# The order of the maxima pair and the score pair in each half of a unit of attention

### What does this kernel compute?

```python
scores = jnp.einsum('bhqd,bhkd->bhqk', q, k) * scale      # layer 0: also causal
scores = scores.at[:, :, 0, -1].set(NEG)                  # layer 1 only
scores = scores.at[:, :, -1, 0].set(NEG)
weights = jax.nn.softmax(scores, axis=-1)
out = jnp.einsum('bhqk,bhkd->bhqd', weights, v)
```

### Which lines change?

In each half of a step the entries `A` come first and the entry `S` behind them; before, `S` came first. Nothing else of the list changes: the order of the entries `A` among themselves and against all other kinds stays. The lists that ScalarE and VectorE pick from it are the same as before, since ScalarE does nothing for `A` and VectorE nothing for `S`.

```diff
             for s in range(min(after), NU + 1):
                 pairs = [("A", (u, x)) for u in scans.get(s, []) for x in range(1 if narrow_scan(*us[u]) else 2)]
                 for x in range(2):
+                    seq += pairs[(x * len(pairs) + 1) // 2:((x + 1) * len(pairs) + 1) // 2]
                     if (s, x) in score_use:
                         seq.append(("S", (s, x)))
-                    seq += pairs[(x * len(pairs) + 1) // 2:((x + 1) * len(pairs) + 1) // 2]
                     if -6 <= s < 0:
                         seq.append(("warm", 2))
                     if 0 < s <= NU:
```

### What did one profiled run look like?

The page is one execution under the profiler, slowest core; times in us unless marked ns, Lnnn a source line. Parts: engine busy times, 40 slices in busy tenths (PEclk is TensorE's granted clock), DMA queues, the critical chain, the costliest instruction groups (busy, mean ns, idle before and its releaser), DMA issues.

```text
span 993.2 us, 22982 instructions
## 1 busy us (share of the span) xinstructions
PE 882.4 (89%) x9127; PEld 444.7 (45%) x9127; DVE 760.5 (77%) x1156; ACT 653.6 (66%) x1285; POOL 394.4 (40%) x607
## 2 busy tenths in 40 slices
PE   8999899999778889987978778979989999999985
PEld 6777777778533344433653222326322222222233
DVE  4676676856597778887577598866889999999855
ACT  2556556566336777875446558765777888998982
POOL 3765767778442642236254112433341112111240
PEclk9999999999999999998998899989999999999999
DMA  8000000200401144012310710032106000100000
GB/s 303 1 2 1 1 2 1 76 1 2 153 16 28 47 143 123 22 58 69 120 54 6 201 40 23 12 105 92 53 2 205 21 21 21 37 4 2 5 23 22
DMA packets 49599, 52.53 MB, mean 53 GB/s; under 512 B 9067, under 2 KB 40811, under 8 KB 49333
## 3 DMA queue, kind: packets, MB, share of 16 engines
q1 hardware_dynamic: 45204, 48.12, 15.7%
q0 software_dynamic: 4288, 2.94, 1.1%
HBM read 32.37 MB, written 19.68 MB: 52 GB/s over the span
## 4 chain that ended last, share of the span: by engine, by line
PE 36%; DVE 26%; POOL 17%; issue 11%; ACT 7%; DMA 2%; another core or an unknown queue 1%; DVEq 0%; POOLq 0%; ACTq 0%; SPq 0%
DVE arena L1997 18%; PE banks L1659 11%; PE banks L1624 8%; PE banks L1544 5%; ACT arena L1817 4%; POOL arena L383 3%; PE banks L1734 2%; PE banks L1742 2%; POOL arena L899 2%; POOL arena L898 2%; DMA arena<-arena 2%; POOL arena L881 1%; POOL arena L903 1%; POOL arena L386 1%; PE banks L1682 1%
## 5 line engine op out<-in xcount | busy, mean ns | idle before, releaser
L1997 DVE TENSOR_REDUCE arena<-banks 128x2 f32<-128x1024 f32 (+1 forms) x384 | 441.3, 1198 | 58.2 <-PE banks L1544 27.5
L1817 ACT ACTIVATE arena<-banks 128x512 f32<-128x512 f32 (+1 forms) x768 | 409.6, 588 | 113.0 <-PE banks L1624 78.6
L1659 PE MATMUL banks<-arena 128*9 128x256 f32 (+1 forms) x3328 | 252.3, 382 | 5.8 <-ACT arena L1830 3.9
L1624 PE MATMUL banks<-arena 61*128 61x512 bf16 (+4 forms) x896 | 166.3, 371 | 32.4 <-ACT arena L1817 20.1
L1544 PE MATMUL banks<-arena 56*128 56x512 bf16 (+3 forms) x896 | 164.0, 369 | 26.4 <-DVE arena L1997 22.0
L1624 PEld LDWEIGHTS banks<-arena 61*128 61x128 bf16 (+1 forms) x896 | 44.1, 93 | 191.2 <-ACT arena L1817 157.8
L1400 POOL CAST arena<-arena 16x128 bf16<-16x128 f32 x32 | 9.0, 282 | 291.4 <-ACT arena L1885 283.0
L1659 PEld LDWEIGHTS banks<-arena 128*9 128x9 f32 x3328 | 53.1, 89 | 133.5 <-issue 81.2
L1544 PEld LDWEIGHTS banks<-arena 56*128 56x128 bf16 x896 | 45.0, 95 | 51.8 <-DVE arena L1997 41.9
L383 POOL TENSOR_TENSOR arena<-arena 128x8 f32<-128x8 f32 (+1 forms) x35 | 51.3, 1467 | 30.3 <-DVE arena L2161 27.9
L1410 POOL DMA_DIRECT2D arena<-arena x96 | 55.2, 579 | 10.7 <-POOL arena L1403 9.2
(11 more groups left out here) (243 smaller groups left out, 1434.7 us busy)
## 6 DMA issues: line engine op xcount, KB each, us to landing
arena<-k_products SPq DMA_DIRECT2D x32, 224.0 KB
arena<-q_products SPq DMA_DIRECT2D x64, 112.0 KB
arena<-e_w SPq DMA_DIRECT2D x22, 256.0 KB
q_products<-arena SPq DMA_DIRECT2D x12, 384.0 KB, 3.3
k_products<-arena SPq DMA_DIRECT2D x12, 384.0 KB, 3.7
arena<-arena POOLq DMA_DIRECT2D x96, 4.0 KB, 1.8
sorted_rows<-c_pads SPq DMA_DIRECT2D x2, 709.5 KB, 8.7
q_products<-arena SPq DMA_DIRECT2D x4, 288.0 KB, 4.1
```

The lines of the kernel that those rows point to most:

```text
L1624: ins = nc.tensor.matmul(bank(S_BANK + (use + par) % SCORES)[:, at:at + C - o], Ks[n % NS][rows, y, kt * P:(kt + 1) * P], Qs[n % NS][rows, ...
L1659: ins = nc.tensor.matmul(PS[h * VROWS:h * VROWS + VW, AV_BANK, o:end], V[:, b, kt, HG * g + h, :], Pr[u % PROBS][:, h, o:end], start=(kt = ...
L1817: s_.activation(Pr[s % PROBS][:, 2 * x + par, o:C], scores[:, o:C], ACT.Exp) \
L1997: v_.tensor_reduce(of[:, :, x], two_banks[:, :, 0:width], AX.X, ALU.max).then_inc(ring_dve, 1)
```

### How long did it take before?

| what | value |
|---|---|
| time, median of 3 runs | 995.43 us (995.3 to 998.3) |
| profiled execution, its own time | 994.77 us |
| its span in the trace | 993.2 us |
| TensorE (PE) busy | 882.4 us, 89% |
| VectorE (DVE) busy | 760.5 us, 77% |
| ScalarE (ACT) busy | 653.6 us, 66% |
| GpSimd (POOL) busy | 394.4 us, 40% |
| mean granted TensorE clock | 0.975 of full |

### Faster or slower?

New time over old: 1.0065, so slower.

| | before | after |
|---|---|---|
| time, median of 13 runs each | 993.48 us | 1000.29 us |
| lowest to highest | 988.81 to 998.3 us | 996.74 to 1003.93 us |
| span of the profiled execution | 993.2 us | 997.1 us |

The ratio is 1.0065, with a 95% interval of 1.0046 to 1.0084: the change makes the kernel slower by 4.6 to 8.3 us.

The account below looks back on a forecast made before the run. VectorE's reductions were taken to set the pace before, and the circle through ScalarE's exponentials after. 995.4 us plus 11 (7 for 760 to 920 us, 4 for earlier units) gave 1006.4; predicted 1006 us, range 994 to 1017.

Parts of the forecast that it names:

- The loop: Full attention: last exponential, context products, maxima pair, scores, two exponentials take 2.46 us after the change, 2.24 before.
- The pace before: Full attention, 820 to 880 us: VectorE's two reductions set 2.39 us a unit, with ScalarE near it.
- the 4 us for the units ahead of the late stage: Units before 760 us, slower already, were put at 4 us of loss together, by estimate.
- The late stage: From 760 to 920 us, some 67 units were to lose 0.11 us each, 7 us.
- with the other products in between I take 2.50: Full attention: the changed circle of 2.46 us a unit was taken as 2.50 to allow for other products.
- The way to the other side: VectorE fed 0.22 us earlier after inserted products: some 70 gaps, 15 us, giving 980 us; faster by over 0.3%: 0.17.

### Why was the prediction right in direction and too large in size?

The main cause of the measured loss (a ratio of 1.0065, 4.6 to 8.3 us) is that the changed order puts a maxima pair between context products that had to wait for ScalarE and the score pair that ScalarE needs next. A maxima pair is the two products that `A` has TensorE make for a half of a unit, 0.22 us from its start to the next product's; the context products are the multiplications of the exponentials with the values. In full attention a unit with nothing inserted takes 2.33 us where it took 2.22. Nine blocks of eight units, from about 755 to 940 us and called the late stage, take 188.3 us where they took 182.2, 6.1 us more.

With the context products moved half a unit later, so that they no longer wait for the exponentials, the same changed order ran at 2.22 us a unit. The late stage then differed by 2.3 us from that of the kernel before with the same move. The loop through the exponentials is thus about 3.8 of the 6.1 us by experiment, and 4.2 us by the 40 intervals between score starts that are 0.09 to 0.11 us longer in the changed profile. The rest is where the context products wait for ScalarE's copy of a finished block: nine intervals that are 0.22 us longer, 2.0 us together, and 2.3 us in the pair of kernels with the move. That share is read in traces, not tested by itself.

Point by point:

- **The loop.** The prediction closed a circle: last exponential, context products, maxima pair, scores, two exponentials. It exists and sets the pace of such units after the change. In the changed trace its terms are 0.05 us of wait, 0.55 us of context products, 0.23 of maxima, 0.41 from the start of the scores to the exponential, and 1.09 for two exponentials: 2.33 us. Forecast was 2.46. Too large were the start of an exponential behind its scores (0.49 us forecast, read where ScalarE had been idle, 0.41 measured) and the release of the context products (0.1 us, which was partly TensorE's own spacing, against 0.05).
- **The pace before.** Forecast was 2.39 us a unit, from a window's count of matmuls divided by 24. That count holds the inserted products too: the undisturbed unit took 2.22 us and the whole block 19.9 / 8 = 2.49. VectorE was named as the engine that sets this pace. In the undisturbed units it was ScalarE, with twelve exponentials in a row in 6.74 us, 2.25 us a unit; TensorE's waits for VectorE in the late stage were 4.8 us before and after. The errors of pace and loop pointed the same way, so by luck the difference, 0.11 us a unit (after inserted products were counted in), came out as the 0.11 measured between 2.33 and 2.22; over whole blocks it is 0.09.
- **The term of the sum that was mis-sized** is the 4 us for the units ahead of the late stage. It rested on no row. From the first scores of full attention to the late stage the change costs 0.6 us (166.0 us before, 166.6 after; three kernels with the order before take 165.9 to 166.0, three with the changed order 166.6 to 166.8). Ahead of full attention no loss shows. The sum also started from 995.4 us, the median of three runs, where thirteen gave 993.5.
- **The late stage**, 7 us forecast, measured 6.1, and that is closer than its parts. The forecast let each of 67 units lose 0.11 us. The loop lengthened 40 of the 72 units, 4.2 us, and 2.0 us came from the copy, which the forecast did not have.
- **The end of a block.** The prediction took the inserted products into the pace ("with the other products in between I take 2.50") and did not see that the wait for the copy of the context is a second place with the same shape. It is about a third of the late stage's loss.
- **The way to the other side.** VectorE was to be fed 0.22 us earlier behind inserted products, and its idle time ahead of the reductions did fall, from 58.2 to 51.7 us. No gain shows in the time: the undisturbed units run at the pace of the loop.

Whether causal attention, the stage before, loses or gains a little is open. In single profiles full attention begins at 590.0, 590.5 and 591.8 us in three kernels with the order before, and at 587.2, 588.7 and 592.6 in three with the changed order. That scatter hides anything of a few us.

### What carries over to other kernels?

When two independent pieces of work share an in-order engine, ask for each wait who released it and what that engine does until its next input: nothing that could stand elsewhere belongs between a released product and the product that feeds the releaser. Add up that circle and compare it with the pace of the undisturbed unit, read from start to start in the timeline, and not with a window's average, which has other work in it. And keep the feeds evenly spaced: a reorder in only one half of a period can cost more than in both. Here the one half cost 33 us, the other 14, and both together 6.8.

### What did the runs show of the hardware?

- TensorE's matmuls keep their program order, so a ready pair stays behind a waiting one. In the changed profile TensorE turns a block's maxima at 859.97 us, and the maxima pair that follows waits 0.60 us for VectorE and starts at 860.85. The scores behind it start at 861.14; in the kernel before, where they stood ahead of that pair, they started 0.21 us after the turn. The Trainium skill says in "PSUM — Partial Sum Buffer", section "Engine vs sequencer instructions", that a weight load may overlap matmuls in flight, but that matmuls start and complete in program order. The starts in the changed trace agree: the scores' weights are loaded at 826.79 us, beside the maxima pair of 826.78, and the scores themselves start at 827.00.
- Uneven feeding was the surprise. With the maxima pair first in the first half of a unit only, TensorE did the same work and the kernel took 1028.47 us, a ratio of 1.0336 to the kernel before. In the late stage the intervals between score pairs were 1.32 and 1.13 us, where the whole change had 1.24 and 1.09: both maxima pairs stood in the long one, and in the other the scores waited 0.20 us for an exponential.
- Four heads' context products issued together take 0.55 us to the next product, and the last head alone 0.53 us. A finer wait in front of work that runs side by side frees little: the unit went from 2.33 to 2.31 us.
